# A convolution and selective-scan kernel: single projections, a new instruction order, row tiles in the residual

## The chip, the cores and the metric

One Trainium2 chip, eight cores. Each core works on one of eight images by itself; nothing is exchanged between cores. The time is the device time in microseconds of the slowest core. The kernel before: median 1982.33 us of three runs (1981.61 to 1982.38). One further execution was profiled on all cores; its trace is that of core 2.

## The reference, cut to what matters

Per image, x has 128 channels and 128 x 128 positions (N = 16384). Layer 0 is a dilated-convolution attention without softmax, layer 1 a Mamba block with 256 inner channels (DI) and 16 states (S), a group norm, a silu and the residual:

```
branches = [relu(bn(conv(x, w, dilation))) for 4 dilations];  Q = wq·branches;  K = wk·x;  V = wv·x
x = gamma * (vsum + Qn·(Kn Vᵀ)) / (N + Qn·(Kn.sum + eps))          # rank 17 in the channels
xh, z = split(x @ W_in);  xh = silu(xh[t-1]*w[:,0] + xh[t]*w[:,1] + b)
dt_low, B, C = split(xh @ W_x);  dt = softplus(dt_low @ W_dt + b_dt)
h[t] = exp(dt[t]*A) * h[t-1] + dt[t]*B[t]*xh[t];   y[t] = sum_n h[t,n]*C[t,n] + D*xh[t]
o = (y * silu(z)) @ W_out;   out = silu(group_norm(o)) + x
```

All is float32.

## The kernel before, in words

Three phases stand one after another, with a barrier of all engines between them. Phase A makes the convolutions, keys and values and leaves layer 0's result as 17 rows un (u divided by its denominator) in DRAM, with W_in folded into a matrix w_xz over these rows: a projection of layer 1 contracts 17 rows of this position and 17 of the position before, in a layout of 49 partitions (K2).

Phase B works through 32 chunks (NCH) of 512 positions (CH). There is no loop on the device: every engine has one list of instructions, written out by hand for a round km and repeated, where a call for a chunk out of range issues nothing. A helper names its chunk (km, km + 1, ...), so one round holds work of up to five chunks. All order between engines is by counting semaphores (after(...)). For one chunk:

- SP loads un (load_un), B and C rows that have been stored to DRAM and are read back spread over 128 partitions (store_bc, load_b, load_c), and stores the output o (store_o).
- TensorE makes the inner projection (inner, L923) and the gated one (gated, L933), x_dbl (project_x, L944), dt (project_dt, L966), for some states B spread over partitions (spread_b, L975), for C the transposed rows (turn_bc, L954). It sums y in PSUM (y_ps): D·x (add_skip, L984), then 16 states in Y_ORDER, those in WEIGHED as h·C made by GpSimd (add_state, L993), those in TURNED by turning h (turn, L1006, two halves of the chunk), a ScalarE scaling by C, and turning back (add_turned, L1018). Then o = W_out·y (out_product, L1031).
- ScalarE makes silu of z and x (silu_z L776, silu_x L768), dt (softplus L803), for each state and half of DI the decay exp(dt·A) (decay, L812), the scaling of turned states (weigh_turned, L828), low_bc (dt_low, B and C in one tile, low, L787) and the copy of o (copy_out, L838). exp, softplus and silu need different function tables; each change is a table load (L851, L853, L864, L869), which the program issues in every round.
- VectorE runs the scan h of each state and half (run_scan, L1140, 32 per chunk), dt·B·x for four states (weigh, L1118), y·silu(z) (gate, L1150) and statistics of o (L1156).
- GpSimd makes dt·x (make_dtx, L724), dt·B·x of the other 12 states (weigh, L700) and h·C of the WEIGHED states (weigh_out, L714).

PSUM is full: d_a has two slots (DA), y_ps two banks, b_ps one, and three banks (p_ps) are shared by all projections, transposes and o. Each helper's bank is a constant (INNER_BANK, GATED_BANK, ...), and what must have emptied it is passed to the call as a condition. A decay two steps on needs the scan two steps back to be done; the gate of chunk km - 1 needs all its states in y_ps, and stands in VectorE's list of round km.

In round NCH SP also starts phase C's loads (load_ahead): seven 1 MB blocks of o into the space of h as its states come free, and 17 un rows for the residual. Phase C takes the statistics, makes scale and shift with the small input gn, and for eight blocks of 2048 positions does silu (L1259), the residual product gm·u (L1279, 68 rows, four products per block) and the sum (L1320), and stores.

Of the kernel before, what the change touches and what calls it, by code (L numbers as in the profile page):

```python
# [5 lines left out]
F32 = mybir.dt.float32  # L6
# [7 lines left out]
N = H * W  # L14
# [15 lines left out]
KD = 64 + K2  # L30
DI = 256
S = 16
R = 8
# [12 lines left out]
AHEAD_BLOCKS = 7  # L46
GROUPS = CB // CH


def phase_a(nc, t, uq, gmat_dram, un_dram, w_xz):  # L50
# [4 lines left out]
    with ExitStack() as ctx:  # L55
# [38 lines left out]
        taps = sb("taps", [KD, DI])  # L94
# [6 lines left out]
        gmat_t = sb("gmat_t", [C, KD])  # L101
# [11 lines left out]
        turn_ps, den_w, fold_ps = conv_ps[:, 0, 0:KU], conv_ps[:, 1, 0:KU], kv_ps[0:KD, 0]  # L113
# [45 lines left out]
        def _(sp):  # L159
# [12 lines left out]
            for first in (0, 64):  # L172
                sp.dma_start(taps[first:first + 32], t["conv_w"][1].partition_broadcast(32)).then_inc(fold_in, 16)
            sp.dma_start(taps[32:64], t["conv_w"][0].partition_broadcast(32)).then_inc(fold_in, 16)
            sp.dma_start(taps[96:KD], t["conv_w"][0].partition_broadcast(KU)).then_inc(fold_in, 16)

# [97 lines left out]
        def _(pe):  # L274
# [82 lines left out]
            pe.wait_ge(turned, 4)  # L357
# [4 lines left out]
        def _(dve):  # L362
# [58 lines left out]
            dve.wait_ge(fold_in, 96)  # L421
# [6 lines left out]
            for rows in (slice(0, KU), slice(32, K2), slice(64, 64 + KU), slice(96, KD)):  # L428
                nc.vector.tensor_copy(gmat_t[:, rows], turn_ps).then_inc(turned, 1)
# [3 lines left out]
            for rows in (slice(0, 32), slice(64, 96)):  # L433
                nc.vector.tensor_copy(w_xz[rows, DI:2 * DI], fold_ps[rows, DI:2 * DI]).then_inc(folded, 1)
# [19 lines left out]
ON_DVE = [2, 4, 13, 15]  # L454
ON_POOL = [n for n in range(S) if n not in ON_DVE]
TURNED = [0, 1, 6, 8, 9, 10, 11, 13, 14, 15]
WEIGHED = [n for n in range(S) if n not in TURNED]
WS, NT = len(WEIGHED), len(TURNED)
Y_ORDER = [0, 1, 6, 2, 8, 9, 3, 10, 11, 4, 13, 5, 14, 7, 15, 12]
# [26 lines left out]
def phase_b(nc, t, w_xz, h, b_all, gm, un_dram, gmat_dram, o_dram, bc_dram, moments):  # L486
# [6 lines left out]
    with ExitStack() as ctx:  # L493
# [7 lines left out]
        w_x = sb("w_x", [128, 2, 96])  # L501
        w_dt = sb("w_dt", [96, DI])
        one_row = sb("one_row", [96, 1])
# [7 lines left out]
        un = sb("un", [KD, 2, CH])  # L511
        xc = sb("xc", [128, XB, 2, CH])
        zs = sb("zs", [128, ZB, 2, CH])
        low_bc = sb("low_bc", [96, 2, CH])
        spread = sb("spread", [48, len(ON_DVE), 128])
# [11 lines left out]
        o_sb = sb("o_sb", [128, CH])  # L527
# [16 lines left out]
        o_ahead, gm_zeroed, gm_in, u_ahead = stage("o_ahead"), stage("gm_zeroed"), stage("gm_in"), stage("u_ahead")  # L544
# [39 lines left out]
        def _(sp):  # L584
# [45 lines left out]
            def load_ahead(km):  # L630

                if km != NCH:
                    return
# [751 lines left out]
```

## Time and profile before

| | us |
|---|---|
| median of three runs | 1982.33 |
| the profiled execution, its own time | 1980.54 |
| span of its trace on core 2 | 1977.2 |
| TensorE busy | 1766.0 (89%) |
| ScalarE busy | 1559.2 (79%) |
| VectorE busy | 1512.8 (77%) |
| GpSimd busy | 1427.0 (72%) |
| first and last gate of phase B (L1150 starts) | 439.2, 1904.6 |
| phase C: first instruction of VectorE | 1914.84 |

Busy shares are means over three unlike phases, so a stage is read by itself: the windows view gives busy time in a stretch, the waits view what an engine stood for, the timeline each instruction with its start, its duration and, in brackets, the idle time before it with what ended it. PEclk is the granted clock of TensorE as a share of 2.4 GHz. A float32 product of 512 columns shows as two MATMUL rows, so x4 is two products; durations of neighbours overlap a little.

### The profile page before, as it was taken

The numbers are of one execution on the slowest core, as the hardware profiler recorded it, in microseconds if no ns is written. First come the engines' busy times: TensorE is split into PE (matmuls) and PEld (weight loads), VectorE is DVE, ScalarE is ACT, GpSimd is POOL, SyncE is SP. The second block draws the span as 40 slices with busy tenths as digits, with TensorE's granted clock in tenths as the row PEclk, the third lists the DMA queues.
The fourth block names the chain that finished last, engine by engine and source line by source line (L and its number), as shares of the span: only waits on it lengthen the run. The fifth ranks groups of instructions, "written<-read, shape, count | busy, mean of one in ns | idle before, by whom it ended". The sixth has DMA issues, their size and how long they took to land. (4 is left out here: it accounts for less than half of the span.)

```text
span 1977.2 us, 29308 instructions; the slowest of 8 cores (1974.4 to 1978.3 us)
## 1 busy us (share of the span) xinstructions
PE 1766.0 (89%) x9255; PEld 985.4 (50%) x9255; DVE 1512.8 (77%) x1501; ACT 1559.2 (79%) x2875; POOL 1427.0 (72%) x631
## 2 busy tenths in 40 slices
PE   6999992699999999999999999999999899999878
PEld 2433431255555555555555555555555555555543
DVE  1121213599999999999999999999999999999933
ACT  1232322699999999999999999999999999999962
POOL 2000000699999999999999989899999999999910
PEclk9999996599999999999999999999999999999985
DMA  7000011433333333333333333333333333333263
GB/s 193 5 5 5 5 25 38 157 100 106 106 106 106 108 111 121 106 106 106 112 110 106 116 106 106 106 106 107 107 113 113 121 106 108 120 102 117 81 189 153
DMA packets 50843, 198.75 MB, mean 101 GB/s; under 512 B 9307, under 2 KB 14387, under 8 KB 35332
## 3 DMA queue, kind: packets, MB, share of 16 engines
q1 hardware_dynamic: 47184, 187.29, 30.2%
q10 hardware_dynamic: 3508, 9.59, 1.3%
q8 instruction: 77, 1.26, 0.3%
q14 instruction: 74, 0.61, 0.1%
HBM read 175.70 MB, written 21.15 MB: 100 GB/s over the span
## 5 line engine op out<-in xcount | busy, mean ns | idle before, releaser
L700 POOL TENSOR_TENSOR dbx_p<-dtx,b_all 128x1024 f32<-128x1024 f32 x384 | 895.4, 2362 | 30.4 <-DVE h L1140 22.8
L1140 DVE TENSOR_TENSOR_SCAN h<-d_a,h,dbx_p 128x512 f32<-128x512 f32 x744 | 901.7, 1263 | 8.7 <-ACT d_a L812 5.8
L812 ACT ACTIVATE d_a<-dt,a_neg 128x512 f32<-128x512 f32 x1024 | 704.8, 695 | 67.2 <-DVE h L1140 58.1
L828 ACT ACTIVATE hct<-p_ps,c_t 128x256 f32<-128x256 f32 x1280 | 528.7, 471 | 6.7 <-PE p_ps L1006 3.0
L714 POOL TENSOR_TENSOR hc<-h,c_all 128x1024 f32<-128x1024 f32 x192 | 452.0, 2371 | 95.0 <-DVE h L1140 91.1
L1006 PE MATMUL p_ps<-ident,h 128*128 128x128 f32 x2560 | 377.8, 279 | 67.1 <-ACT hct L828 65.2
L1006 PEld LDWEIGHTS p_ps<-ident,h 128*128 128x128 f32 x2560 | 292.5, 141 | 279.9 <-ACT hct L828 152.6
L993 PE MATMUL y_ps<-hc,ident 128*128 128x512 f32 x768 | 388.9, 631 | 0.0
L1018 PE MATMUL y_ps<-ident,hct 128*128 128x128 f32 x2560 | 324.3, 273 | 1.1 <-ACT hct L828 1.1
L1140 DVE TENSOR_TENSOR_SCAN h<-d_a,h,dbx_v 128x512 f32<-128x512 f32 x248 | 302.4, 1261 | 18.4 <-ACT d_a L812 18.4
L1018 PEld LDWEIGHTS y_ps<-ident,hct 128*128 128x128 f32 x2560 | 289.2, 141 | 38.1 <-issue 34.5
L684 POOL MEMSET gm<- 68x512 f32 x1 | 0.5, 521 | 316.5 <-POOLq L55 316.5
L298 PE MATMUL conv_ps<-image,w_taps 128*32 128x512 f32 x1440 | 222.5, 595 | 0.0
L993 PEld LDWEIGHTS y_ps<-hc,ident 128*128 128x128 f32 x768 | 137.1, 199 | 151.7 <-issue 150.5
L395 DVE RECIPROCAL k_inv<-k_nrm 128x4 f32<-128x4 f32 x32 | 5.7, 178 | 231.2 <-ACT k_nrm L247 231.2
L1118 DVE TENSOR_TENSOR dbx_v<-dtx,b_ps 128x1024 f32<-128x1024 f32 x128 | 152.9, 1194 | 24.0 <-PE b_ps L975 24.0
L975 PE MATMUL b_ps<-low_bc,spread 16*128 16x512 f32 x256 | 145.5, 648 | 10.4 <-DVE dbx_v L1118 10.4
L298 PEld LDWEIGHTS conv_ps<-image,w_taps 128*32 128x32 f32 x1440 | 63.6, 109 | 127.5 <-issue 126.8
L258 ACT ACTIVATE s_sb<-s_ps 1x512 f32<-1x512 f32 x32 | 18.8, 587 | 117.8 <-PE s_ps L312 117.8
L923 PE MATMUL p_ps<-un,w_xz 49*128 49x512 f32 x128 | 43.8, 765 | 73.0 <-ACT zs L776 43.9
L1150 DVE TENSOR_TENSOR y<-y_ps,zs 128x1024 f32<-128x1024 f32 x32 | 39.1, 1223 | 87.9 <-PE y_ps L993 87.9
L724 POOL TENSOR_TENSOR dtx<-dt,xc 128x1024 f32<-128x1024 f32 x32 | 75.7, 2365 | 21.2 <-ACT dt L803 21.2
(130 smaller groups left out, 1356.4 us busy)
## 6 DMA issues: line engine op xcount, KB each, us to landing
b_all<-bc_dram SPq DMA_DIRECT2D x96, 1024.0 KB, 6.2
c_all<-bc_dram SPq DMA_DIRECT2D x96, 512.0 KB, 4.1
image<-in_x SPq DMA_DIRECT2D x4, 2048.0 KB, 18.2
o_dram<-o_sb SPq DMA_DIRECT2D x32, 256.0 KB, 3.8
h<-o_dram SPq DMA_DIRECT2D x8, 1024.0 KB, 7.6
out<-r_t ACTq DMA_DIRECT2D x8, 1024.0 KB, 3.9
un<-un_dram SPq DMA_DIRECT2D x128, 32.0 KB
un<-un_dram SPq DMA_DIRECT2D x128, 2.0 KB
```

The source lines that it names most:

```text
L298: return nc.tensor.matmul(conv_ps[BR * (i + 1):BR * (i + 2), p], w_taps[:, i, n, :], image[:, y1:y1 + ROWS, x1:x1 + W], start=False, stop= ...
L700: nc.gpsimd.tensor_tensor(dbx_p[:, i % POOL_SLOTS], dtx[:, km % 2], b_all[:, at % BSLOTS, i % CG].unsqueeze(1).broadcast_to([128, 2, CH]), ...
L714: nc.gpsimd.tensor_tensor(hc[:, run % HC], h[:, n], c_all[:, at % CSLOTS, i % CW].unsqueeze(1).broadcast_to([128, 2, CH]), ALU.mult).then_ ...
L724: nc.gpsimd.tensor_tensor(dtx[:, km % 2], dt[:, km % 2], xc[:, km % XB], ALU.mult).then_inc(dtx_done, 1)
L812: nc.scalar.activation(d_a[:, run % DA], dt[:, km % 2, half], ACT.Exp, scale=a_neg[:, half, n:n + 1]).then_inc(a_done, 1)
L828: last = nc.scalar.activation(hct[:, run % TURN_SLOTS, 2 * i + j], p_ps[:, TURN_BANK[i], 256 * j:256 * j + 256], ACT.Identity, scale=c_t[: ...
L975: nc.tensor.matmul(b_ps[:, run % BPS], spread[32:48, ON_DVE.index(n)], low_bc[32:48, km % 2], start=True, stop=True).then_inc(b_mm, 1)
L993: last = nc.tensor.matmul(y_ps[:, half], ident[:], hc[:, run % HC, half], start=False, stop=(n == Y_ORDER[-1]))
L1006: last = nc.tensor.transpose(p_ps[:, TURN_BANK[i], 256 * j + 128 * half:256 * j + 128 * half + 128], h[:, n, half, c0:c0 + 128], ident[:])
L1018: last = nc.tensor.matmul(y_ps[:, half, 128 * j:128 * j + 128], hct[:, (NT * km + ti) % TURN_SLOTS, j, 128 * half:128 * half + 128], ident ...
L1118: nc.vector.tensor_tensor(dbx_v[:, i % DVE_SLOTS], dtx[:, km % 2], b_ps[:, run % BPS].unsqueeze(1).broadcast_to([128, 2, CH]), ALU.mult).t ...
L1140: nc.vector.tensor_tensor_scan(h[:, n, half], d_a[:, run % DA], dbx, zero_col[:] if km == 0 else h[:, n, half, CH - 1:CH], ALU.mult, ALU.a ...
```

## The change

- un is held once (49 partitions) instead of twice; w_xz, w_x, w_dt, low_bc and the constants lose their second copy, and with it eight loads of un per chunk become two. The two halves of inner, gated and project_dt, which were pairs of matmuls in two halves of the array's rows, are now two single matmuls with a call and a place of their own.
- spread_b contracts all 64 rows of low_bc with a selection matrix of 64 rows, instead of 16.
- Which states GpSimd, VectorE, the turning and the weighting take changes (ON_DVE, TURNED, Y_ORDER; 4, 10 and 16 entries as before), the PSUM banks change hands, and the lists of all five engines are written in another order. dt and dt·x are now made two chunks ahead instead of one, and o is copied one round later.
- o_sb has two buffers, each with a semaphore of its own for its stores.
- In load_ahead the un rows come before the blocks of o, and the store of chunk 30 before both. Phase B no longer waits for these loads to land at its end; phase C waits block by block. Where the residual took 68 rows (four groups of 17) against a matrix with zeros, each group now stands on 32 partitions of its own, and its product contracts 17 rows there: four row tiles, four PSUM banks.

```diff
-INNER_BANK, GATED_BANK, DT_BANK, TURN_BANK = (1, 0), (1, 2), (0, 1), (1, 0)
-X_BANK, TBC_BANK, OUT_BANK = 2, 2, 2
+INNER_BANK, GATED_BANK, DT_BANK, TURN_BANK = (2, 0), (0, 1), (1, 2), (2, 1)
+X_BANK, TBC_BANK, OUT_BANK = 0, 1, 0
...
-                for half in range(2):
-                    rows = slice(64 * half, 64 * half + K2)
-                    nc.tensor.matmul(p_ps[:, INNER_BANK[half]], w_xz[rows, 128 * half:128 * half + 128], un[rows, p],
-                                     start=True, stop=True).then_inc(xh_mm[half], 1)
+                nc.tensor.matmul(p_ps[:, INNER_BANK[half]], w_xz[:, 128 * half:128 * half + 128], un[:, p],
+                                 start=True, stop=True).then_inc(xh_mm[half], 1)
...
-                nc.tensor.matmul(b_ps[:, run % BPS], spread[32:48, ON_DVE.index(n)], low_bc[32:48, km % 2],
+                nc.tensor.matmul(b_ps[:, run % BPS], spread[:, ON_DVE.index(n)], low_bc[:, km % 2],
...
-                run_scan(km, 6, 0)
-                run_scan(km, 6, 1)
-                gate(km - 1)
+                gate(km - 1)
+                run_scan(km, 6, 0)
+                weigh(km, 12)
+                run_scan(km, 6, 1)
...
                 for g in range(GROUPS):
-                    last = nc.tensor.matmul(res_ps[:, k % 2, CH * g:CH * g + CH], gm[:, g], u_t[0:KU * GROUPS, k],
+                    last = nc.tensor.matmul(res_ps[:, k % 2, CH * g:CH * g + CH], gm[32 * g:32 * g + KU],
+                                            u_t[32 * g:32 * g + KU, k],
                                             start=True, stop=True)
```

TensorE, the end of a round, before: L933 is the gated pair, L923 the inner pair, the L993 behind it the last state of y_ps, L984 the next chunk's skip.

```order
L993 MATMUL y_ps<-hc,ident 128x512 x2
L1018 MATMUL y_ps<-ident,hct 128x128 x8
L933 MATMUL p_ps<-un,w_xz 128x512 x2
L923 MATMUL p_ps<-un,w_xz 128x512 x2
L993 MATMUL y_ps<-hc,ident 128x512 x2
L1006 MATMUL p_ps<-ident,h 128x128 x8
L984 MATMUL y_ps<-xc,diag_d 128x512 x2
```

The same place after: L916 is gated, L908 inner, L974 the last state, L965 the skip, L987 half turns of the next chunk's states, L956 a spread.

```order
L956 MATMUL b_ps<-low_bc,spread 128x512
L987 MATMUL p_ps<-ident,h 128x128 x8
L999 MATMUL y_ps<-ident,hct 128x128 x8
L916 MATMUL p_ps<-un,w_xz 128x512
L987 MATMUL p_ps<-ident,h 128x128 x4
L908 MATMUL p_ps<-un,w_xz 128x512
L974 MATMUL y_ps<-hc,ident 128x512 x2
L916 MATMUL p_ps<-un,w_xz 128x512
L908 MATMUL p_ps<-un,w_xz 128x512
L987 MATMUL p_ps<-ident,h 128x128 x4
L965 MATMUL y_ps<-xc,diag_d 128x512 x2
```

The two halves stand apart, and the last state comes ahead of the second gated and the second inner half, where it stood behind both pairs.

ScalarE, the middle of a round, before: a table load, two silus of z, two of x, a table load.

```order
L864 ACT_TABLE_LOAD
L776 ACTIVATE zs<-p_ps 128x512 x2
L768 ACTIVATE xc<-p_ps,conv_b 128x512 x2
L869 ACT_TABLE_LOAD
```

The same place after:

```order
L850 ACT_TABLE_LOAD
L762 ACTIVATE zs<-p_ps 128x512
L754 ACTIVATE xc<-p_ps,conv_b 128x512
L762 ACTIVATE zs<-p_ps 128x512
L754 ACTIVATE xc<-p_ps,conv_b 128x512
L855 ACT_TABLE_LOAD
```

The silus of z and x alternate; the number is the same.

SP, the end of phase B and the start of phase C, after: L620 stores o (chunks 30 and 31), L631 loads the un rows of the residual, L642 blocks of o, L1221 gn, L1225 the last block.

```order
L620 DMA o_dram<-o_sb 128x512
L631 DMA b_all<-un_dram 16x8x512
...
L631 DMA b_all<-un_dram 1x8x512
L642 DMA h<-o_dram 128x2048 x7
L620 DMA o_dram<-o_sb 128x512
L490 UNCONDITIONAL_BRANCH
L1219 UNCONDITIONAL_BRANCH
L1221 DMA gn<-in_gn 128x2
L1225 DMA h<-o_dram 128x2048
```

Before, the seven blocks stood first, then the un rows, and behind them both stores (as one row, x2); the store of chunk 30 is now ahead of the loads.

## Rows read from the trace of the kernel before

**Rows 1.** Windows: stretch, us, busy time per engine (instructions), PEclk, DMA share, GB/s.
```profile
487.63:1777.81 1290.18, 1185.18 (x5942) 710.71 (x5941) 1199.94 (x1026) 1207.99 (x2269) 1192.94 (x515) 0.98 0.37 110
...
1061.29:1108.74 47.45, 43.32 (x220) 26.09 (x221) 44.57 (x38) 44.79 (x85) 44.16 (x20) 1.00 0.40 111
```

**Rows 2.** Timeline of VectorE, the gate: start us, us, instruction, [idle before, releaser].
```profile
1013.25 1.23 DVE L1150 TENSOR_TENSOR y<-y_ps,zs 128x1024 f32<-128x1024 f32 x1 [3.40 <-PE y_ps L993]
...
1060.01 1.22 DVE L1150 TENSOR_TENSOR y<-y_ps,zs 128x1024 f32<-128x1024 f32 x1 [1.74 <-PE y_ps L993]
...
1822.74 1.20 DVE L1150 TENSOR_TENSOR y<-y_ps,zs 128x1024 f32<-128x1024 f32 x1
...
1867.17 1.20 DVE L1150 TENSOR_TENSOR y<-y_ps,zs 128x1024 f32<-128x1024 f32 x1
```

**Rows 3.** Waits of VectorE, 400 to 1860 us: us in total, times, longest.
```profile
DVE h L1140 <- ACT d_a L812: 23.0, 44, 1.0
```

**Rows 4.** Timeline of TensorE at the inner projection, two chunks.
```profile
1008.52 1.53 PE L923 MATMUL p_ps<-un,w_xz 49*128 49x512 f32 x4 [1.39 <-ACT zs L776]
1009.98 3.23 PE L993 MATMUL y_ps<-hc,ident 128*128 128x512 f32 x4
...
1057.98 1.98 PE L993 MATMUL y_ps<-hc,ident 128*128 128x512 f32 x4
```

**Rows 5.** Windows, two microseconds within the first of these.
```profile
1010.00:1012.00 2.00, 2.00 (x5) 0.97 (x4) 0.00 (x0) 1.83 (x3) 2.00 (x2) 0.50 0.03 12
```

**Rows 6.** Timeline of ScalarE, the stretch of silus.
```profile
1006.57 1.28 ACT L864 ACT_TABLE_LOAD   x1
1007.87 1.08 ACT L776 ACTIVATE zs<-p_ps 128x512 f32<-128x512 f32 x2
1010.16 1.26 ACT L768 ACTIVATE xc<-p_ps,conv_b 128x512 f32<-128x512 f32 x2 [1.20 <-PE p_ps L923]
...
1012.73 0.69 ACT L812 ACTIVATE d_a<-dt,a_neg 128x512 f32<-128x512 f32 x1
```

**Rows 7.** Timeline of VectorE, scans and a product.
```profile
1014.39 14.43 DVE L1140 TENSOR_TENSOR_SCAN h<-d_a,h,dbx_p 128x512 f32<-128x512 f32 x12
...
1035.79 1.19 DVE L1118 TENSOR_TENSOR dbx_v<-dtx,b_ps 128x1024 f32<-128x1024 f32 x1
```

**Rows 8.** Timeline of TensorE: the pair of dt, a spread, two full products.
```profile
994.99 1.13 PE L966 MATMUL p_ps<-low_bc,w_dt 32*128 32x512 f32 x4
...
997.96 1.12 PE L975 MATMUL b_ps<-low_bc,spread 16*128 16x512 f32 x2
...
1025.59 1.88 PE L944 MATMUL p_ps<-xc,w_x 128*96 128x512 f32 x4
```

**Rows 9.** Timeline of GpSimd, five products in a row.
```profile
1001.71 11.59 POOL L700 TENSOR_TENSOR dbx_p<-dtx,b_all 128x1024 f32<-128x1024 f32 x5
```

**Rows 10.** Timeline of TensorE at the start of phase B.
```profile
345.67 3.70 PE L944 MATMUL p_ps<-xc,w_x 128*96 128x512 f32 x4 [2.97 <-ACT xc L768]
...
350.23 2.08 PE L966 MATMUL p_ps<-low_bc,w_dt 32*128 32x512 f32 x4 [0.86 <-ACT low_bc L787]
```

**Rows 11.** Timeline of the last 90 us: VectorE, ScalarE (ACTq: its DMA issue), TensorE.
```profile
1890.43 0.67 DVE L1156 BATCH_NORM_STATS2 stats<-o_sb 128x6 f32<-128x512 f32 x1
...
1919.05 4.08 ACT L1259 ACTIVATE act_t<-h,shift,scale 128x2048 f32<-128x2048 f32 x2
1926.24 0.38 ACTq L1247 DMA_DIRECT2D out<-r_t  x1
...
1916.61 54.96 PE L1279 MATMUL res_ps<-b_all,gm 68*128 68x512 f32 x64
```

**Rows 12.** Timeline of SP's queue there.
```profile
1872.41 21.41 SPq L643 DMA_DIRECT2D h<-o_dram  x7
```

**Rows 13.** Windows, while these loads run.
```profile
1896.00:1900.00 4.00, 4.00 (x27) 2.99 (x26) 0.00 (x0) 3.96 (x6) 0.00 (x0) 1.00 1.00 301
```

**Rows 14.** The stores of o (L628): all 32, the last line of the line's answer.
```profile
DMA to landing us min/median/max: 2.0/4.0/11.1
```

More of the change, by code:

```diff
@@ L627, in store_o @@
                 after(sp, "o_copied", km + 1)
-                sp.dma_start(o_dram[:, km * CH:(km + 1) * CH], o_sb[:]).then_inc(o_stored, 16)
+                sp.dma_start(o_dram[:, km * CH:(km + 1) * CH], o_sb[:, km % 2]).then_inc(o_stored[km % 2], 16)
             def load_ahead(km):
-                if km != NCH:
+                if km != AHEAD_AT:
                     return
                 per_block = S // NCB
+                after(sp, "dbxp_done", len(ON_POOL) * NCH)
+                for g in range(GROUPS):
+                    u_of_group = un_dram[:, CH:CH + N].rearrange("k (j g n) -> k j g n", g=GROUPS, n=CH)[:, :, g]
+                    for rows in (slice(0, 16), slice(16, KU)):
+                        sp.dma_start(u_blocks(b_all)[32 * g + rows.start:32 * g + rows.stop], u_of_group[rows]
+                                     ).then_inc(u_in, 16)
                 for k in range(AHEAD_BLOCKS):
@@ L930, in gated @@
                     after(pe, name, runs)
-                for half in range(2):
-                    rows = slice(64 * half, 64 * half + K2)
-                    nc.tensor.matmul(p_ps[:, GATED_BANK[half]], w_xz[rows, DI + 128 * half:DI + 128 * half + 128],
-                                     un[rows, km % 2], start=True, stop=True).then_inc(z_mm[half], 1)
+                nc.tensor.matmul(p_ps[:, GATED_BANK[half]], w_xz[:, DI + 128 * half:DI + 128 * half + 128], un[:, km % 2],
+                                 start=True, stop=True).then_inc(z_mm[half], 1)
             def project_x(km, *bank_free):
@@ L943, in project_x @@
                 for half in range(2):
-                    last = nc.tensor.matmul(p_ps[0:96, X_BANK], w_x[:, half], xc[:, km % XB, half], start=(half == 0),
+                    last = nc.tensor.matmul(p_ps[0:64, X_BANK], w_x[:, half], xc[:, km % XB, half], start=(half == 0),
                                             stop=(half == 1))
@@ L963, in project_dt @@
                 after(pe, "low_done", km + 1)
-                for half in range(2):
-                    rows = slice(64 * half, 64 * half + 32)
-                    nc.tensor.matmul(p_ps[:, DT_BANK[half]], w_dt[rows, 128 * half:128 * half + 128],
-                                     low_bc[rows, km % 2], start=True, stop=True).then_inc(dt_mm[half], 1)
+                nc.tensor.matmul(p_ps[:, DT_BANK[half]], w_dt[:, 128 * half:128 * half + 128], low_bc[0:32, km % 2],
+                                 start=True, stop=True).then_inc(dt_mm[half], 1)
             def spread_b(km, n):
@@ L1194, in _ @@
                 run_scan(km, 15, 0)
+                weigh(km + 1, 0)
                 run_scan(km, 15, 1)
-                weigh(km + 1, 2)
+                statistics(km - 2)
+                weigh(km + 1, 9)
             after(dve, "bn_done", NCH)
@@ L1229, in phase_c @@
         rooted = sem("rooted")
-        o_in = [sem(f"o_in{k}") for k in range(NCB)]
         silu_done = sem("silu_done")
@@ L1239, in _ @@
             sp.dma_start(gn[:], t["gn"]).then_inc(gn_in, 16)
+            for p in range(2):
+                sp.wait_ge(o_stored[p], 8 * NCH)
             for k in range(AHEAD_BLOCKS, NCB):
```

306 lines of the change are left out of this document (145 added, 161 removed).

## The prediction

> **What bounds the kernel now.** I read the windows view first, by stage, then who waits for whom, then the timeline of each engine through one chunk, and last the timeline of the tail. The middle stage (the scan) has 32 chunks of 512 positions; 27 of them take 1290.18 us, 47.78 us each, so all 32 some 1530 of the 1977 us, with VectorE busy 1199.94, ScalarE 1207.99, GpSimd 1192.94 and TensorE 1185.18 [rows 1]: four engines at 92 to 94%, so what counts is not the busiest engine but the waits that VectorE, which runs the serial scans, cannot escape. Two such waits stand out. VectorE's gate (L1150) waits for TensorE's last sum into y_ps, 1.74 us in one kind of chunk and 3.40 us in the other [rows 2]; and scans wait for the decay d_a, 23.0 us over the stage, about 0.8 per chunk [rows 3]. Where neither is there, between the gates of the last two complete chunks (no projections are left to make), a chunk takes 1867.17 - 1822.74 = 44.43 us [rows 2]. That is VectorE's floor. 44.4 + 1.7 + 0.8 is 46.9; chunks without the long wait do take 46.8 to 47.5, and the rest is the long wait.
>
> Why the gate is late: TensorE stands before the inner projection (L923) until ScalarE has emptied a PSUM bank with the silu of z, 1.39 us, and only behind it comes the last state sum (L993) that the gate needs. In the chunk of the rows the granted clock then is 0.50, the 1.2 GHz level, and four passes of L993 take 3.23 us, where another chunk has 1.98 [rows 4, 5]. That is the 3.40 us kind of chunk; 13 of the 28 gates from 487.63 to 1777.81 us are of it. ScalarE pays too: 1.20 us until the inner projection is there [rows 6].
>
> **The change, per chunk.** The time that VectorE can lose is set by ScalarE's longest stretch without a decay, since d_a has two slots: decay (6,1) starts when scan (5,1) ends, and scan (7,0) needs the decay behind the stretch. After the change that stretch is decay 0.69, table 1.28, four silus 1.08 + 1.26, table 1.28, decay 0.69 [rows 6]: 6.3 us. TensorE's wait inside it goes, since the projections are now single matmuls in three banks, and while one half is made the other half's silu runs. VectorE has in the same time: gate 1.2, scan 1.2, one product (weigh) 1.2, scan 1.2 [rows 2, 7], a little closer together than these durations: 4.7 us. So a stall of about 1.6 is left in each chunk, where 1.74 or 3.40 stood. The other stretch (table, softplus, table) is moved to the end of the chunk: decay 0.69, 1.28, softplus (put at the 1.08 of two silus, as many columns), 1.28, decay 0.69 is 5.0, and beside it VectorE now has two scans and two products, 4.8, and the statistics: most of the 0.8 of d_a goes. The last state sum now stands ahead of the second gated and second inner matmul, so the gate no longer waits for a silu.
>
> TensorE pays. Lone row-tiled matmuls cost nearly what a pair does: 1.12 for one spread, 1.13 for a pair; two full matmuls take 1.88 [rows 8]. Each of three pairs becomes two lone matmuls: between 1.88 - 1.13 = 0.75 (two behave like full ones) and 1.12 more each. I take 0.9, nearer the upper row because the gated and inner halves are put apart, between 128-row work: 3 x 0.9 = 2.7. TensorE is busy 43.3 of an undisturbed 47.45 us chunk [rows 1]; 46.0 would be left full in 46.8. So its cover is nearly gone. Between its wait for state 14's second half and the gate it has a transpose of low_bc, four half transposes, a spread, one state's turned sum, two projections and the last state: some 8 us, which brings y about 1 to 1.7 us after VectorE would like it. The 1.6 us stall for d_a comes behind the gate and hides that; beyond it every microsecond is paid. For this I add 0.7 to the floor: 44.4 + 1.6 + 0.7 = 46.7, and take 46.8. Bounds: 45.2 (floor plus half the stretch) and 49 (third rival). 28 chunks x (47.8 - 46.8) = -28 us.
>
> GpSimd has 19 products per chunk as before, 11.59 / 5 = 2.32 each [rows 9], 44.1: under 46.8, with its wait now ahead of state 11's weighting. Spreads over 64 rows instead of 16 stream the same 512 columns: nothing, bounded by 0.26 per spread either way (1.12 against half of 1.88), four per chunk. un in two loads instead of eight, fewer weights and fewer fold copies: SP's and VectorE's queues have room, at most 1 us at the start, included below.
>
> **The start.** dt is now made two chunks ahead, so the first decay waits for the second chunk's projections and softplus too. With TensorE at 1.2 GHz a pair took 2.08 and two full matmuls 3.70 [rows 10]. Two pairs on the way to the first scan split, 2 x 1.6, and dt of chunk 1 (3.7, less what was there) with its tables come ahead of the first scan; the fewer loads and the softplus that chunk 0 no longer holds give part back: +4 us, between 0 and +8.
>
> **The tail.** I count from E, the end of the last scans (1890.43, where the statistics behind them start). Before, the first silu starts at E + 28.6 [rows 11], and eight blocks of 6.8 us follow, because 64 passes of the residual take 54.96 us at the low clock [rows 11]; the span ends at E + 86.8. Four row tiles: from the cold pair (2.08 for two against 1.85 for one) the second tile costs 0.23, so four cost about 2.5 us a block instead of 6.8, and ScalarE's silu 2.09 with a store of 0.38 [rows 11] sets the pace, some 2.5. That alone would be -34. But the loads move. SP now issues the store of chunk 30 first, which waits for a copy that ScalarE reaches two tables and eight half-turns after the last decay, about E + 4.3, and only then the residual rows and seven 1 MB blocks of o; before, the blocks went out from 1872.41 on, E - 18 [rows 12]. 8.4 MB at 301 GB/s [rows 13] land at about E + 34. What hides it is nothing: phase C's small load of gn is issued on SP behind them, and every scale waits for it. A store issued behind the same loads took 11.1 us to land, where the median is 4.0 [rows 14]. So silu starts near E + 36 and the first store near E + 41. Then either ScalarE's pace, 7 x 2.5 + 4, or 8.4 MB at 301 GB/s: the end is E + 62 to E + 71. I take E + 67: -20, between -16 and -24. Two changes are hidden by these loads: o_sb held twice (the last copy no longer waits for the store of [rows 14], at most 11 us), and eight table loads of 1.28 that ScalarE now has around its last copy, four of them, 5 us, behind it, where before none was. Without that cover they would move the start of the tail one to one.
>
> The Trainium skill, "DMA: Bandwidth & Descriptors", section "Queues, rings and completion order", says that an engine takes descriptors of one ring in order but that completion is not first-in-first-out by issuer. By its first half gn waits as I have it, and the 11.1 us of [rows 14] agree. If gn overtook the blocks, silu would start near E + 23, and the DMA engines, with 17.8 MB from E + 4.3, would end it near E + 60: 7 us less, which the range holds.
>
> **Sum.** The profiled execution took 1980.54 with a span of 1977.2 on this core; it lies 1.8 under the median of 1982.33, and I subtract from the median. +4 - 28 - 20 = -44: 1938 us.
>
> **Rivals.**
> 1. ScalarE alone decides, TensorE keeps up and its clock stays at 2.4 GHz in all chunks. For it: even with the 1.39 wait the clock falls in some chunks only; in the 47.45 us chunk it is 1.00 throughout [rows 1]. Then 45.8 per chunk: -56 and -20 + 4: 1910.
> 2. The wait is only changed for another: TensorE's added 2.7 us take the gain, the chunk stays near 47.6: -6 - 20 + 4: 1960. For it: TensorE's 46.0 of work; against: its old wait of 1.39 goes.
> 3. Slower: TensorE becomes the bound. Place: from the last turned half to the gate. Its queue runs in order, and where y comes more than 1.6 us late the gate is paid in full, and with it the next chunk's skip and transposes. With one stretch at 1.2 GHz in each chunk, 1.7 as now, and 46.0 of work plus waits of 1.4, a chunk takes 49.1: +36 - 20 + 4: 2002. It beats the tail from 48.4 per chunk on.
> 4. The row tiles don't overlap: 6.8 us a block from E + 36: the end at E + 97, +10 instead of -20: 1968. Against it: pairs overlap in every chunk.
>
> **How the numbers follow.** Forecast 47%, first rival 20%, second 17%, third 11%, fourth 5%. The range holds the forecast's own +-15, the first rival to 1897 and the second and fourth: 1896 to 1976. About 0.2% (4 us) is what can be told from no change. Faster takes the forecast, the first two rivals and most of the fourth: 86%; same 4%, from the edges of the third and fourth; slower 10%.
>
> **What would show it.** In the changed profile: gates 46.8 us apart; no wait of over 1.4 us before an inner projection; VectorE's largest wait before scan (7,0), for d_a, about 1.6 or less; TensorE busy about 98% of a chunk; granted clock 1.00 through a whole chunk; first scan some 4 us later; the blocks of o issued 20 us later against E, the first silu near E + 36 with gn as its releaser; residual passes about 2.5 us a block. Gates over 48 us apart with the gate waiting for y_ps, or the granted clock at 0.50 in each chunk, would make it wrong.

## The result, and the profile after

The changed kernel takes 1959.18 us (median of 4 runs, 1955.89 to 1960.33) where the kernel before takes 1982.36 beside it (4 runs): a ratio of 0.9879, 95% interval 0.9862 to 0.9896. That is 23 us less. The forecast was 44 less, 1938; the measured time lies in its range (1896 to 1976) and nearest to the second rival's 1960. All times compared here are of executions in which neither die ran at a lower clock; the profiled execution of the last kernel below had one die that did, and its rows are from a core of the other.

Windows of the changed kernel, 27 chunks from gate to gate and one chunk alone (columns as in [rows 1]):

```profile
484.36:1765.51 1281.15, 1242.69 (x5941) 717.92 (x5942) 1208.19 (x1027) 1210.72 (x2269) 1190.62 (x514) 1.00 0.32 109
1006.16:1053.59 47.43, 46.02 (x221) 26.59 (x222) 44.74 (x39) 44.83 (x85) 44.11 (x20) 1.00 0.32 109
```

Against [rows 1]: 27 chunks went from 1290.18 to 1281.15, 9.0 us less. The granted clock is 1.00 over these chunks where its mean was 0.98, and TensorE is busy 46.02 of a chunk, 2.7 more than the 43.32 of an undisturbed chunk before. VectorE's busy time rose by 8.3 us (1199.94 to 1208.19), so it stood idle 17.3 us less.

All chunks are now alike, 47.42 to 47.60, 47.45 on average. Before, most were long or short by turns, and the short ones are no measure: the 46.76 from 1013.25 to 1060.01 in [rows 2] begins at a gate that had itself waited 3.40 us. Among the 27, only three lie between two gates that both waited about 1.74, and they are 47.19, 47.45 and 47.19 long. The first of them, timeline of VectorE before:

```profile
630.14 1.22 DVE L1150 TENSOR_TENSOR y<-y_ps,zs 128x1024 f32<-128x1024 f32 x1 [1.74 <-PE y_ps L993]
...
677.33 1.22 DVE L1150 TENSOR_TENSOR y<-y_ps,zs 128x1024 f32<-128x1024 f32 x1 [1.75 <-PE y_ps L993]
```

An undisturbed chunk has not become shorter. What the scans gained is that the chunks with half the clock are gone.

Who waits for whom over these 27 chunks (us in total, times, longest), TensorE of the kernel before, from 487.63 to 1777.81:

```profile
PE p_ps L923 <- ACT zs L776: 38.1, 27, 1.7
```

and TensorE and VectorE of the changed kernel:

```profile
PE p_ps L937 <- ACT hct L814: 15.3, 27, 0.6
PE p_ps L908 <- ACT zs L762: 0.2, 1, 0.2
...
DVE y L1133 <- PE y_ps L974: 47.3, 28, 1.7
DVE h L1123 <- ACT d_a L798: 14.7, 54, 0.6
DVE dbx_v L1101 <- PE b_ps L956: 9.2, 26, 0.4
```

The wait ahead of the inner projection, 38.1 us, is gone (0.2). What VectorE waits for is told by its timeline through one chunk (the four waits with their rows):

```profile
1006.16 1.23 DVE L1133 TENSOR_TENSOR y<-y_ps,zs 128x1024 f32<-128x1024 f32 x1 [1.71 <-PE y_ps L974]
...
1011.26 4.81 DVE L1123 TENSOR_TENSOR_SCAN h<-d_a,h,dbx_p 128x512 f32<-128x512 f32 x4 [0.38 <-ACT d_a L798]
...
1035.97 1.22 DVE L1101 TENSOR_TENSOR dbx_v<-dtx,b_ps 128x1024 f32<-128x1024 f32 x1 [0.37 <-PE b_ps L956]
...
1039.72 12.16 DVE L1123 TENSOR_TENSOR_SCAN h<-d_a,h,dbx_p 128x512 f32<-128x512 f32 x10 [0.16 <-ACT d_a L798]
```

1.71 + 0.38 + 0.37 + 0.16 = 2.62 of waits in each chunk, and 44.74 busy: 47.4. In [rows 2] the gate's wait alone was 1.74 or 3.40. The 0.37 is a wait for TensorE's spread of a state (b_ps), which VectorE did not have before the change.

The tail, counted again from E, the statistics behind the last scans: timelines of VectorE, ScalarE, TensorE and SyncE's queue in the changed kernel (they answer [rows 11 and 12]):

```profile
1886.08 0.67 DVE L1139 BATCH_NORM_STATS2 stats<-o_sb 128x6 f32<-128x512 f32 x1
...
1924.67 0.16 DVE L1295 RECIPROCAL m<-g_std 128x1 f32<-128x1 f32 x1 [16.80 <-DMA gn<-in_gn]
...
1925.57 4.08 ACT L1242 ACTIVATE act_t<-h,shift,scale 128x2048 f32<-128x2048 f32 x2 [16.06 <-DVE shift L1298]
...
1891.62 0.32 SPq L620 DMA_DIRECT2D o_dram<-o_sb  x1
1891.98 4.62 SPq L631 DMA_DIRECT2D b_all<-un_dram  x8
1896.80 3.42 SPq L642 DMA_DIRECT2D h<-o_dram  x7
1900.27 0.42 SPq L620 DMA_DIRECT2D o_dram<-o_sb  x1
1905.22 0.34 SPq L1221 DMA_DIRECT2D gn<-in_gn  x1
1924.41 0.32 SPq L1225 DMA_DIRECT2D h<-o_dram  x1
```

E is 1886.08 (1890.43 before), the first silu comes at E + 39.5 (E + 28.6 before), held by gn, which was issued at 1905.22 and is there 19 us later; the span ends at E + 70.3 (E + 87.9 before). The rows of the kernel before are of core 2, whose span is 1978.3; the 1977.2 in the table ahead of the prediction, from which its E + 86.8 comes, is the span of core 6, as are the busy times there. Sum of the three stages, both kernels on core 2: the first scan starts 4.6 us later (366.19 before, 370.76 after), the scans up to E take 8.9 less, the tail takes 17.6 less: 21.9, the difference of the two spans.

### The profile page after: what moved, and what is told of

It is laid out like the page before. It is cut to its first block and busy times, and to the rows that moved or that the text cites. A ratio compares the mean times of both kernels' runs of the same rounds, so it can differ in the third digit from the quotient of the medians.

```text
span 1956.4 us, 29149 instructions; the slowest of 8 cores (1948.2 to 1956.4 us)
## 1 busy us (share of the span) xinstructions
PE 1803.8 (92%) x9255; PEld 980.9 (50%) x9255; DVE 1522.2 (78%) x1497; ACT 1566.6 (80%) x2879; POOL 1424.1 (73%) x630
## 3 DMA queue, kind: packets, MB, share of 16 engines
q1 hardware_dynamic: 43888, 184.99, 28.7%
q8 instruction: 78, 1.28, 0.3%
## 5 line engine op out<-in xcount | busy, mean ns | idle before, releaser
L814 ACT ACTIVATE hct<-p_ps,c_t 128x256 f32<-128x256 f32 x1280 | 522.5, 471 | 18.6 <-PE p_ps L987 16.4
L987 PEld LDWEIGHTS p_ps<-ident,h 128*128 128x128 f32 x2560 | 286.7, 141 | 270.7 <-issue 149.1
L987 PE MATMUL p_ps<-ident,h 128*128 128x128 f32 x2560 | 377.8, 281 | 37.9 <-ACT hct L814 31.9
L974 PE MATMUL y_ps<-hc,ident 128*128 128x512 f32 x768 | 367.0, 601 | 0.0
L974 PEld LDWEIGHTS y_ps<-hc,ident 128*128 128x128 f32 x768 | 130.9, 190 | 137.5 <-issue 137.5
L956 PE MATMUL b_ps<-low_bc,spread 64*128 64x512 f32 x256 | 146.3, 652 | 1.2 <-DVE dbx_v L1101 1.2
L908 PE MATMUL p_ps<-un,w_xz 49*128 49x512 f32 x128 | 76.8, 684 | 29.5 <-DMA un<-un_dram 28.5
## 6 DMA issues: line engine op xcount, KB each, us to landing
h<-o_dram SPq DMA_DIRECT2D x8, 1024.0 KB, 14.7
```

Of the source, the lines that this page charges most:

```text
L814: last = nc.scalar.activation(hct[:, run % TURN_SLOTS, 2 * i + j], p_ps[:, TURN_BANK[i], 256 * j:256 * j + 256], ACT.Identity, scale=c_t[: ...
L908: nc.tensor.matmul(p_ps[:, INNER_BANK[half]], w_xz[:, 128 * half:128 * half + 128], un[:, p], start=True, stop=True).then_inc(xh_mm[half], 1)
L956: nc.tensor.matmul(b_ps[:, run % BPS], spread[:, ON_DVE.index(n)], low_bc[:, km % 2], start=True, stop=True).then_inc(b_mm, 1)
L974: last = nc.tensor.matmul(y_ps[:, half], ident[:], hc[:, run % HC, half], start=False, stop=(n == Y_ORDER[-1]))
L987: last = nc.tensor.transpose(p_ps[:, TURN_BANK[i], 256 * j + 128 * half:256 * j + 128 * half + 128], h[:, n, half, c0:c0 + 128], ident[:])
```

## The experiments

Times here are the ratio to the kernel before, measured on the same chip, times 1982.4. "Chunk" is the mean of the 27 chunks between the second gate and the 29th, from one window of each kernel's trace; E and the end as above. "No idle tables" leaves out ScalarE's table loads that no silu or softplus follows.

| kernel | ratio (95%) | us | chunk | E | end - E |
|---|---|---|---|---|---|
| before | 1 | 1982 | 47.78 | 1890.4 | 87.9 |
| changed | 0.9879 (0.9862 to 0.9896) | 1958 | 47.45 | 1886.1 | 70.3 |
| changed, state 15 early | 0.9942 (0.9924 to 0.9960) | 1971 | 47.84 | 1901.6 | 69.6 |
| before, lone projections | 1.0052 (1.0032 to 1.0073) | 1993 | 48.18 | 1903.9 | 85.2 |
| before, row tiles | 0.9850 (0.9833 to 0.9868) | 1953 | 47.87 | 1891.0 | 60.5 |
| before, both of these | 0.9898 (0.9879 to 0.9917) | 1962 | 48.19 | 1906.9 | 54.9 |
| changed, gn early | 0.9882 (0.9864 to 0.9900) | 1959 | - | 1885.5 | 71.0 |
| changed, loads first | 0.9789 (0.9766 to 0.9813) | 1941 | 47.47 | 1885.4 | 53.2 |
| changed, decay ahead | 1.0939 (1.0917 to 1.0960) | 2169 | 54.54 | - | - |
| decay ahead and product moved | 1.0727 (1.0679 to 1.0775) | 2127 | 52.92 | - | - |
| both of these, loads first, no idle tables | 1.0607 (1.0588 to 1.0625) | 2103 | 52.97 | - | - |
| changed, product moved, tail | 0.9834 (0.9814 to 0.9853) | 1949 | 47.81 | 1899.5 | 50.5 |
| the same, state 15 early | 1.0135 (1.0117 to 1.0152) | 2009 | 49.91 | - | - |
| loads first, no idle tables | 0.9768 (0.9754 to 0.9782) | 1936 | 47.44 | 1885.4 | 49.2 |

### Changed, state 15 early: is it TensorE's lateness?

```diff
+                add_state(km, 15)
                 inner(km + 3, 0, ...)
-                add_state(km, 15)
```

> The changed kernel, but TensorE adds the last state (15) ahead of the first lone inner projection instead of behind it. The state's product is ready at 1002.7 in the trace, before the inner projection starts at 1003.09, so the last term that the gate waits for is done about 1.1 us sooner in every chunk. Theory 1 (ScalarE's silu stretch ends last: scan (7,0) starts 6.8 us behind the end of scan (5,1) because its decay is made then): the gate's wait falls from 1.71 to about 0.7, the wait of scan (7,0) for d_a rises from 0.38 to about 1.4, the chunk stays 47.4, the time stays 1959 (1956 to 1962). Theory 2 (TensorE's lateness at the gate ends last): the gate's wait falls by 1.0 and nothing takes its place: 46.4 a chunk, 28 x 1.0 = 28 us less, 1931.

It got slower: 0.9942, 1971. The gate's wait fell, and more than that came back as waits for d_a and zs. Waits of VectorE and of TensorE from 486 to 1765 us, some 27 chunks (us in total, times, longest):

```profile
DVE h L1123 <- ACT d_a L798: 57.2, 58, 2.4
DVE y L1133 <- PE y_ps L974: 11.8, 27, 0.5
...
PE p_ps L908 <- ACT zs L762: 10.7, 26, 0.5
```

Timeline of TensorE at the second inner projection of two chunks:

```profile
536.52 1.18 PE L908 MATMUL p_ps<-un,w_xz 49*128 49x512 f32 x2 [0.41 <-ACT zs L762]
...
1255.70 1.12 PE L908 MATMUL p_ps<-un,w_xz 49*128 49x512 f32 x2 [0.41 <-ACT zs L762]
```

Windows of the chunk ahead of the first, of 2 us behind the first, and of the chunk with the second:

```profile
486.32:534.21 47.89, 46.91 (x221) 27.48 (x221) 44.86 (x38) 44.96 (x85) 44.04 (x20) 0.96 0.33 108
...
538.00:540.00 2.00, 2.00 (x6) 1.21 (x5) 0.97 (x1) 1.97 (x3) 2.00 (x2) 0.50 0.45 125
...
1253.42:1300.87 47.45, 45.64 (x221) 26.64 (x222) 44.75 (x39) 44.91 (x85) 44.13 (x20) 1.00 0.31 109
```

The gates wait 11.8 us in all where it was 47.3, and the scans 57.2 for d_a where it was 14.7. Of the 28 chunks from the first gate on 12 are 47.4 to 47.5 long, as in the changed kernel, at a clock of 1.00: being early at the gate buys nothing, and theory 1 holds as to what ends last. The other 16 are 47.9 to 48.0, two of them 49.7, and neither theory had them. TensorE, early now, waits in every chunk ahead of the second inner projection, 0.41 us for zs in most. In these 16 chunks the granted clock is 0.50 right behind that wait; in the 12 the same wait leaves it at 1.00. So the fall comes at the wait here, but the wait does not always bring it. In the changed order the last state fills the time until ScalarE has emptied the bank (0.2 us of this wait in 27 chunks), and no chunk loses the clock.

### Before, with lone projections only

```diff
-                    rows = slice(64 * half, 64 * half + K2)
+                    rows = slice(0, K2)
```

(in both x and z projections, and 0 to 31 for dt)

> The kernel before with one edit: both halves of each projection read the same rows 0 to 48 (0 to 31 for dt), so that no two matmuls lie on different row groups; order and everything else as before. Theory 1 (the pairs were what TensorE saved, and what it had too much rest for): TensorE's busy time rises from 43.3 to about 46 a chunk, the granted clock is 1.00 in all chunks, the chunks slowed by the half clock are gone (about 10 us less), and the longer projections ahead of the gate cost 0 to 1.1 us a chunk: 1972 to 2003, 1983 as the value. Theory 2 (the half clock came from the place of the wait ahead of the inner projection, which stays): half-clock chunks remain with the added work: 1995 to 2015.

1.0052, 10 us slower, in the bounds of theory 1 and 10 above its value. TensorE's wait for zs over 27 chunks:

```profile
PE p_ps L923 <- ACT zs L776: 0.6, 2, 0.4
```

Window of one chunk:

```profile
489.50:537.30 47.80, 45.65 (x223) 27.20 (x221) 44.39 (x38) 45.09 (x85) 44.18 (x20) 1.00 0.33 110
```

The wait for zs goes from 38.1 to 0.6 and the clock to 1.00 in most chunks, in the old order too: TensorE is so much later that the bank is empty when it comes. But each chunk now is 47.80, with the gate waiting 2.61, where the two kinds before had a mean of 47.78. The lone matmuls cost what the clock gives back. Three chunks of about 51 us make the rest of the 10 us. Windows within the first of them:

```profile
1076.00:1096.00 20.00, 19.90 (x101) 12.26 (x100) 19.80 (x18) 18.99 (x39) 17.97 (x9) 1.00 0.29 109
1096.00:1104.00 8.00, 8.00 (x23) 4.19 (x22) 5.32 (x5) 5.87 (x9) 6.19 (x4) 0.57 0.11 19
```

Here TensorE was busy 19.90 of 20 us before the clock fell, and none of the three chunks has a wait for zs. So that wait is not the only place where the clock falls, and why it falls here no run shows.

### Before, with row tiles only, and with both

```diff
-                    last = nc.tensor.matmul(..., gm[:, g], u_t[0:KU * GROUPS, k],
+                    last = nc.tensor.matmul(..., gm[32 * g:32 * g + KU], u_t[32 * g:32 * g + KU, k],
```

> The kernel before with one edit: the residual's matmuls read 17 rows of a row group of their own (four row tiles) instead of 68 rows. Scans and the queues of the tail are as before. Theory 1 (the tail was bound by the residual's TensorE time, 55 us for 16 blocks): the tail from the first silu on takes about the 31 us that it takes in the changed kernel, and the first silu stays near E+28.6, since gn is as early as before: the end at E+60, 27 us less, 1955. Theory 2 (the four row tiles run one behind the other and the transfers of o and out set the pace): at most 4 us less, 1978 or more.

0.9850, 1953: 30 us less, more than the whole change gives. Timeline of TensorE, two blocks of the residual in each row (16 instructions, as 64 were eight blocks):

```profile
1919.77 3.79 PE L1279 MATMUL res_ps<-b_all,gm 17*128 17x512 f32 x16
1926.67 4.29 PE L1279 MATMUL res_ps<-b_all,gm 17*128 17x512 f32 x16 [3.10 <-DVE r_t L1321]
```

3.79 and 4.29 for two blocks where [rows 11] has 54.96 / 8 = 6.87 for one. TensorE then waits for VectorE, and the tail ends at E + 60.5.

> The kernel before with two edits: lone projections (rows 0 to 48 for both halves) and the residual in four row tiles; the loop orders, the copies of un, the spreads and o_sb as before. Theory 1 (the two edits add): 30 us less from the row tiles, 10 us more from the lone projections: 1962, and what is left of the change (its orders) is worth 3 us in sum. Theory 2 (they do not add, since the lone projections cost only where the clock falls): 1953 to 1957 or 1970 and more.

0.9898, 1962: the two edits add as theory 1 has it. So all that is left of the change, its orders and copies, is worth 4 us (5.4 by the spans), and by the table these are two large terms of opposite signs: E comes 20.8 earlier in the changed kernel than in this one (which also has two chunks of 51 and 54 us), and the tail behind E is 15.4 longer.

### The tail: gn early, then loads first

```diff
+            sp.dma_start(gn[:], t["gn"]).then_inc(gn_in, 16)     # with the weights, at the start of the phase
...
-            sp.dma_start(gn[:], t["gn"]).then_inc(gn_in, 16)     # in the last phase
```

> The changed kernel, but the group norm's weights gn are loaded with the weights at the start of the second phase and not behind the rows of un and seven blocks of o at its end. Theory 1 (gn, 16.8 us waited for, is what the first silu of the tail is late for): the first silu moves from E+39.5 to about E+26 (the first blocks of o land then), the 31 us behind it stay or grow by a few, as loads and stores then share the engines of the DMA: 8 to 13 us less, 1949. Theory 2 (the transfers of o and out set the tail anyway): the first silu is earlier but the end is not, 4 us less at most, 1955 or more.

0.9882: no gain, theory 2's number; what ends last is one late store. Timelines of ScalarE and of SyncE's queue:

```profile
1908.98 4.08 ACT L1240 ACTIVATE act_t<-h,shift,scale 128x2048 f32<-128x2048 f32 x2
...
1947.71 2.09 ACT L1240 ACTIVATE act_t<-h,shift,scale 128x2048 f32<-128x2048 f32 x1 [13.44 <-DMA h<-o_dram]
...
1900.15 0.42 SPq L620 DMA_DIRECT2D o_dram<-o_sb  x1
1936.92 0.32 SPq L1223 DMA_DIRECT2D h<-o_dram  x1
```

The first silu is 16.6 us earlier, at E + 23.4. Then ScalarE waits for blocks of o, the last one 13.44 us: its load is issued only when the store of chunk 31 has landed, and that store, issued at 1900.15 behind seven blocks, took until 1936.9 (36.7 us; 24.1 in the changed kernel). The stores of out now ran beside it, which is the likely reason for the added time.

```diff
                 load_ahead(km)          # blocks of o first, the rows of un behind them
                 store_o(km - 2)
```

(in place of store_o, then the rows of un, then the blocks; with gn early)

> The changed kernel with the tail's queue on SyncE as in the kernel before: the seven blocks of o are loaded ahead of the store of chunk 30 and ahead of the rows of un, and gn is loaded at the start of the second phase. What the scans do is left as changed. Theory 1 (the order on SyncE's queue is what the tail lost: in the run with gn alone moved, the last load of o was issued at 1936.9, 36 us after the store of chunk 31 that it waits for, because that store lies behind seven blocks and the rows of un): the first silu at about E+23, the last load of o no later than E+30, the end about 31 us behind the first silu: E+55, 14 to 16 us less than the changed kernel, 1943 to 1946. Theory 2 (loads of o, rows of un and stores of out share one rate, whatever their order): the end stays near E+70, 1955 to 1960.

0.9789, 1941, theory 1. The same rows:

```profile
1908.80 4.08 ACT L1240 ACTIVATE act_t<-h,shift,scale 128x2048 f32<-128x2048 f32 x2
...
1888.29 5.31 SPq L641 DMA_DIRECT2D b_all<-un_dram  x8
1893.64 5.79 SPq L620 DMA_DIRECT2D o_dram<-o_sb  x2
1908.33 0.33 SPq L1223 DMA_DIRECT2D h<-o_dram  x1
```

The first silu is no earlier than with gn alone, but the last load of o goes out at 1908.33 and not at 1936.92: the end at E + 53.2. So the order on SyncE's queue cost the change 17 us. Loads first with gn left late was not run.

### Decay ahead of the stretch, in a buffer of its own

```diff
                 decay(km, 6, 1)
+                decay(km, 7, 0)         # into d_x, 128x512 in SBUF; d_a stays in PSUM
                 nc.scalar.preload_act_table_set("silu_and_others")
```

> The changed kernel, with the decay of scan (7,0) made ahead of ScalarE's silu stretch into a buffer of its own (128x512 in SBUF), so that VectorE has one scan more (1.2 us) to do while ScalarE changes tables and makes the silus. Theory 1 (ScalarE's stretch ends last, the gate's wait for TensorE nearly so): the wait for d_a of 0.38 goes, the gate's 1.71 stays: 47.05 a chunk, 10 us less, 1949. Theory 2 (TensorE is what sets the chunk, 46.0 of 47.4 busy, and the wait for d_a only fills what TensorE leaves): the gate's wait grows by what the d_a wait loses, 47.4 a chunk, no change, 1959.

1.0939, 186 us slower than the kernel before and 210 slower than the changed one; both theories fall. Timelines of VectorE and GpSimd:

```profile
1036.35 1.28 DVE L1125 TENSOR_TENSOR_SCAN h<-d_a,h,dbx_p 128x512 f32<-128x512 f32 x1
1037.54 6.97 DVE L1125 TENSOR_TENSOR_SCAN h<-d_x,h,dbx_p 128x512 f32<-128x512 f32 x1
...
1036.45 4.67 POOL L703 TENSOR_TENSOR hc<-h,c_all 128x1024 f32<-128x1024 f32 x2
1041.08 2.35 POOL L689 TENSOR_TENSOR dbx_p<-dtx,b_all 128x1024 f32<-128x1024 f32 x1
1045.86 4.71 POOL L689 TENSOR_TENSOR dbx_p<-dtx,b_all 128x1024 f32<-128x1024 f32 x2 [2.43 <-DVE h L1125]
```

The same scan takes 6.97 us with its decay in SBUF, 1.28 with it in PSUM. It ends 1.1 us behind the last of three products that GpSimd had to do; from then on GpSimd waits for VectorE, and the clock falls (0.92 on average). The edit tested something else than its expectation said, and the question of cover stays open by it. The Trainium skill, "SBUF — State Buffer", section "Who interferes with whom", says that a VectorE instruction with two inputs in SBUF and a GpSimd instruction that reads SBUF exclude each other, and that the later one blocks until the first has finished; the trace agrees with a block, but the 6.97 us span three products and not one.

> The kernel of the run before (decay of scan (7,0) ahead of the stretch), and VectorE's product 9 moved from the end of the chunk into the stretch behind the gate (product 12 behind scan (6,1)), with TensorE's spread 9 where spread 12 stood and spread 12 ahead of the skip. It takes away the 0.37 us that VectorE waits for spread 9 at the end of a chunk, and gives the stretch one product more of cover. Theory 1 (each of VectorE's waits is a term of its own): 0.37 less again: 46.7 a chunk, 20 us less than the changed kernel, 1939. Theory 2 (TensorE sets the chunk): 47.4, or more if the spread in its new place is late for product 12: 1959 to 1965.

> The edits of the three other kernels of this call together, and ScalarE's table loads left out in the chunks at the end where no silu or softplus follows them (four behind the last copy of o, some more in the two chunks ahead of it). Theory 1 (chunk terms and tail terms add): 20 us from the chunks, 15 from the tail's queue and 5 from the table loads that stand ahead of the first instruction of the last phase: 1919. Theory 2 (TensorE sets the chunks, and the tail is set by the transfers): 1950 or more; the tail alone 1938 to 1943.

Both hold the same scan (a mean of 5.50 us in the first of them) and are slow by it: 1.0727 and 1.0607, chunks of 52.9 and 53.0. They say nothing of the theories.

### Product 9 moved into the stretch, without the decay

```diff
                 gate(km - 1)
+                weigh(km, 9)
                 run_scan(km, 6, 0)
-                weigh(km, 12)
                 run_scan(km, 6, 1)
+                weigh(km, 12)
...
                 statistics(km - 2)
-                weigh(km + 1, 9)
```

(spread 9 where spread 12 stood on TensorE, spread 12 ahead of the skip; the tail as in loads first, without the table loads that nothing follows)

> The changed kernel with the tail's queue of the run with loads first, without the table loads at the end that no silu or softplus follows, and with VectorE's product 9 moved into ScalarE's stretch (with spread 9 where spread 12 stood, spread 12 ahead of the skip), the decay left where it is in PSUM. Theory 1 (ScalarE's stretch ends last in a chunk, VectorE has too little to do beside it): 1.2 us more of VectorE's work lie beside the stretch, the wait for d_a of 0.38 and the wait of 0.37 for spread 9 go, the gate's 1.71 stays: 46.7 a chunk, 20 us less; with the tail's 17 and up to 5 for the tables: 1918 to 1922. Theory 2 (TensorE sets the chunk): 47.4 a chunk, the gate's wait larger by 0.7; the tail alone: 1937 to 1942.

0.9834, 1949: the tail's gain came, the chunk is 47.72, 0.27 longer, and not 46.7. Timeline of VectorE, from the end of one chunk into the next:

```profile
997.08 2.46 DVE L1128 TENSOR_TENSOR_SCAN h<-d_a,h,dbx_v 128x512 f32<-128x512 f32 x2 [1.05 <-ACT d_a L799]
999.76 12.17 DVE L1128 TENSOR_TENSOR_SCAN h<-d_a,h,dbx_p 128x512 f32<-128x512 f32 x10 [0.23 <-PE p_ps L992]
1013.64 1.23 DVE L1138 TENSOR_TENSOR y<-y_ps,zs 128x1024 f32<-128x1024 f32 x1 [1.71 <-PE y_ps L979]
...
1019.39 4.80 DVE L1128 TENSOR_TENSOR_SCAN h<-d_a,h,dbx_p 128x512 f32<-128x512 f32 x4
```

Behind the gate the wait for d_a is gone, as theory 1 says: the scans at 1019.39 wait for nothing. But the product had been the cover of ScalarE's other stretch, the softplus between two table loads; there the wait for d_a is 1.05 now, where 0.37 (for the spread) and 0.16 (for d_a) stood. 1.71 + 1.05 + 0.23 is 2.99 against 2.62. Covered work was moved from one stretch to the other, and nothing was gained.

> The kernel of the run before, and state 15 ahead of the lone inner projection as in the first run of this study. Theory 1: the gate's wait falls from 1.71 to 0.46 and, with 1.2 us more of cover, the wait for d_a grows only to about 0.8 where it was 1.96: 46.3 a chunk at full clock, 10 us less than the run before; but TensorE then has 46.0 of 46.3 to do, so half-clock chunks as in the first run (0.45 each in every other chunk) would take 6 of it back: 1912 to 1920. Theory 2 (the half clock costs more than the wait): slower than the run before, 1925 or more.

1.0135, 2009, theory 2 and worse. Window over 27 chunks:

```profile
486.16:1833.60 1347.44, 1303.91 (x5941) 749.76 (x5942) 1211.74 (x1027) 1211.29 (x2269) 1189.88 (x514) 0.94 0.31 103
```

TensorE's wait for zs from 486 to 1800 us:

```profile
PE p_ps L913 <- ACT zs L763: 11.5, 27, 0.7
```

A wait for zs in every chunk, a mean clock of 0.94, 49.9 a chunk: as with state 15 early in the first experiment, but five times as dear (2.1 us a chunk, where it was 0.4).

### The best of them

```diff
+                if km < NCH - 1:
                     nc.scalar.preload_act_table_set("silu_and_others")
```

(and likewise for the other three loads of a chunk, the softplus one chunk earlier; with gn early and loads first)

> The changed kernel with the two edits that gained and none of those that cost: gn early and the blocks of o loaded ahead of the store and the rows of un (the run with loads first: 1940), and ScalarE's table loads left out where no silu or softplus follows them. Theory 1 (the four loads of 1.28 behind the last copy of o hold ScalarE, and with it the barrier ahead of the last phase, until 1904.2 in the run with loads first, where the last copy ends at 1899.1): the first instructions of the last phase come 3 us sooner, the rows of un, landed at 1907.2 there, are late next: 2 to 3 us less, 1937 to 1939; chunks of 47.45 as in the changed kernel. Theory 2 (the stores of out set the end, one behind the other, whatever the start): no change, 1940 to 1941.

0.9768 (0.9754 to 0.9782), 1936: 46 us below the kernel before, a little more than expected. The 4 us below loads first lie within the two intervals, which overlap, but the traces have them too: the end at E + 49.2 where it was E + 53.2. Timelines of ScalarE and TensorE on core 1:

```profile
1897.57 0.60 ACT L826 ACTIVATE o_sb<-p_ps 128x512 f32<-128x512 f32 x1 [6.84 <-PE p_ps L1017]
1900.24 1.28 ACT L1236 ACT_TABLE_LOAD   x1 [2.07 <-PEq L490]
...
1904.35 4.08 ACT L1244 ACTIVATE act_t<-h,shift,scale 128x2048 f32<-128x2048 f32 x2
...
1904.35 3.80 PE L1265 MATMUL res_ps<-b_all,gm 17*128 17x512 f32 x16 [2.30 <-DMA b_all<-un_dram]
```

ScalarE enters the last phase 2.1 us behind its last copy, and no longer behind four table loads; the first silu is at E + 19.0, and the residual now waits for the rows of un.

## Why the prediction was right or wrong

The direction and the range were right. The size was wrong, mostly by one term, the gain of a chunk. Step by step:

- **Start, +4.** Measured 4.6.
- **TensorE.** 46.0 busy a chunk was forecast, 46.02 measured; the clock 1.00 in all chunks, no wait of 1.4 ahead of an inner projection: all three as said. Why the clock stays up had not been worked out. The experiments show a part of it: TensorE hardly waits for zs any more, since lone projections make it later (0.6 us of that wait in the old order, 0.2 in the new), and where an edit brings the wait back, the half clock comes back in 16 of 28 chunks of one kernel and in all of another. The three long chunks with lone projections in the old order lost the clock without such a wait, so the wait is not the whole cause.
- **The chunk, -28: this step failed.** 27 chunks gained 9.0 us, 0.33 each and not 1.0. The sum was 44.4 (floor) + 1.6 (stall for ScalarE's stretch) + 0.7 (TensorE) = 46.7. Measured, VectorE is busy 44.74, not 44.4 (no run isolates why); the gate and the decay behind it cost 1.71 + 0.38 = 2.09 where 1.6 + 0.7 = 2.3 was put, a fair hit in sum, though most of it stands at the gate and not behind it. And 0.37 + 0.16 are waited for beside the softplus, which the prediction took to be covered and put at nothing: 0.37 of it is for TensorE's spread, 0.16 for d_a. So it is the floor and the second stretch, 0.9 together, that were too low. The second error was the comparison. 47.78 is a mean over chunks with the half clock and without, and the 46.8 us chunks that the prediction read as free of the long wait begin at a gate that was late by it. Undisturbed ones were at 47.2 to 47.45 already, so without the long wait a chunk could be 0.3 to 0.6 us shorter than the mean, not 1.0.
- **TensorE's lateness and ScalarE's stretch are one term, not two.** "The 1.6 us stall comes behind the gate and hides that" was right: with state 15 early the gate's wait fell by 1.25, and the chunks that kept their clock were as long as before.
- **The tail, -20.** Measured 17.6 less; on core 2 the forecast's E + 67 is 20.9 less. The blocks of o went out 28.7 us later against E (E - 18.0 before, E + 10.7 after), not 20. The row tiles are worth 27.4 in the old tail (E + 87.9 to E + 60.5), at 2.1 us a block where 2.5 was put. The loads behind the store cost 17 (E + 70.3 against E + 53.2). That gn would be the releaser of the first silu was right, at E + 39.5 for E + 36; that it is *the* cost was not: with gn early the end did not move, as the store of chunk 31 was even later, and the last block with it. The prediction's case without the wait for gn had the first silu near E + 23, which gn early reached (E + 23.4), and the end near E + 60, which it did not (E + 71.0). There its working has a slip too: 17.8 MB at 301 GB/s are 59 us, from E + 4.3 to E + 63.
- **Rivals.** The first had the clock right and the chunk (45.8) wrong. The second (1960: the wait is changed for another, chunk near 47.6) was the nearest in time and in mechanism; that it came within a microsecond is in part luck, as its -6 for the chunks and -20 for the tail were -9 and -17.6. The third, the half clock in each chunk, did not come in the changed kernel, but two experiments ran into it, one in 16 of 28 chunks (47.84 on average) and one in all (49.91). The fourth is excluded by the row tiles alone.

What stays open: what makes the clock fall. In the changed kernel TensorE waits 0.6 us at L937 in each chunk with the clock at 1.00 throughout; in the first experiment 0.41 us ahead of L908 is followed by 0.50 in 16 chunks and by 1.00 in 12; and with lone projections in the old order it fell three times in chunks without a wait for zs. And no run covered both of ScalarE's stretches at once, so the 46.7 us chunk was neither reached nor excluded.

## What to carry to other kernels

Take a mean over stages apart before a gain per stage is worked out: where disturbed and undisturbed rounds alternate, an edit that removes the disturbance gains the difference to the undisturbed round, and no more. A round counts as undisturbed only if it also begins on time: one that follows a late round looks short. Work moved beside one stretch is taken from beside another, so sum the cover of all of them. At the end of a kernel read the whole queue: of several transfers that were late behind the same loads, moving one alone gained nothing here, and moving the loads as well gained 17 us.

## What the runs showed of the hardware that was not expected

- A scan of 128x512 takes 1.27 us with one of its inputs in PSUM and 6.77 (median of 31, 3.26 to 7.99) with both in SBUF while GpSimd works through its own products. All of VectorE's two-input work in the scans has one input in PSUM; moving a single one, in each chunk, cost 210 us against the changed kernel.
- TensorE's granted clock fell to 0.50 behind a wait of 0.41 us for zs in a chunk of which it was busy 46.91 of 47.89 us, and stayed at 1.00 behind the same wait in others. It also fell at the end of 20 us in which TensorE was busy for 19.90.
- A 256 KB store of o, which lands in 2.2 us at the median in the changed kernel, took 24.1 us there behind seven loads of 1 MB, and 36.7 with gn early, when the stores of out ran beside it.
